# Six streams of phases, and an order of its own for each of four engines

## What was changed

`TURNS` becomes four strings, one for each of TensorE, VectorE, ScalarE and GpSimd; SP goes by TensorE's. The banks are dealt out in TensorE's order. The phases themselves, their instructions and their waits are the same, but for the bank that each product has and so whom it waits for.

```diff
-TURNS = ("b2 t m3 t b2 m b2 m b t m b t b m3 b6 m2 a3 b m2 a m2 b2 s b2 a b a m b s b a m s a s2 a2 m s2 b s b2 s a2 m b3 m3 b2 a "
...
+TURNS = {
+    "tensor": ("b2 t m t m b4 m p m b2 t b5 m b2 m a b m2 b a m a b a m b2 s a m b m3 b a2 m a m a m s a t s m s p "
...
+    "vector": ("b2 t m t m b m b5 m t p b3 m b t b3 m2 b3 a m a m a2 m b2 a s m3 a m2 b m a m a2 s a s m s m s m s "
...
-        merged, left = [], {s: list(p) for s, p in phases.items()}
-        for turn in TURNS.split():
...
+        def in_turns(turns):
+
+            merged, left = [], {s: list(p) for s, p in phases.items()}
+            for turn in turns.split():
+                s = STREAMS[turn[0]]
+                for _ in range(int(turn[1:] or 1)):
+                    merged.append((s, left[s].pop(0)))
+            assert not any(left.values()), left
+            return merged
+
+        merged = {engine: in_turns(turns) for engine, turns in TURNS.items()}
...
-        for s, phase in merged:
+        for s, phase in merged["tensor"]:
             for key in fills.get((s, phase), ()):
...
-        def both(streams, begin):
+        def both(engine, streams, begin):
...
-                for s, phase in merged:
+                for s, phase in merged[engine]:
                     if s in now and now[s] == phase:
```

More of the change, by code:

```diff
@@ L22 @@
 STREAMS = {"p": "pre", "m": "mid", "s": "second", "b": "back", "a": "att", "t": "tail"}
-TURNS = ("b2 t m3 t b2 m b2 m b t m b t b m3 b6 m2 a3 b m2 a m2 b2 s b2 a b a m b s b a m s a s2 a2 m s2 b s b2 s a2 m b3 m3 b2 a "
-         "m a m s m b2 a b m a b m a m b m a2 m a3 m a m a m a p m2 a m2 a m a m b p m2 b2 m b2 m b p m a4 m p a m a p m a2 p2 a "
-         "p a")
+TURNS = {
[12 rows of a table added]
+}
 AHEAD = {"pre": 2, "mid": 1, "second": 1, "back": 0, "att": 0, "tail": -1}
@@ L454, in tail_stream @@
                 sp.dma_start(out[b].rearrange("(t p) f -> p t f", p=P), h_sb[:]).then_inc(stored, 16)
-            both({"pre": pre_stream, "mid": mid_stream, "tail": tail_stream}, begin)
+            both("tensor", {"pre": pre_stream, "mid": mid_stream, "tail": tail_stream}, begin)
             sp.wait_ge(stored, 16 * B)
@@ L552, in tail_stream @@
                 root(b, 4)
-            both({"pre": pre_stream, "mid": mid_stream, "back": back_stream, "att": att_stream, "tail": tail_stream}, begin)
+            both("gpsimd", {"pre": pre_stream, "mid": mid_stream, "back": back_stream, "att": att_stream,
+                             "tail": tail_stream}, begin)
         @block.tensor
@@ L858, in att_stream @@
                     last.then_inc(filled(key), 1)
-            both({"pre": pre_stream, "mid": mid_stream, "second": second_stream, "back": back_stream,
+            both("tensor", {"pre": pre_stream, "mid": mid_stream, "second": second_stream, "back": back_stream,
                   "att": att_stream}, begin)
@@ L1000, in att_stream @@
                     drain(b, f"f{m}", fs_t[:, m, :], ACT.Relu, bias=fb1_c[:, m:m + 1])
-            both({"pre": pre_stream, "mid": mid_stream, "second": second_stream, "back": back_stream,
+            both("scalar", {"pre": pre_stream, "mid": mid_stream, "second": second_stream, "back": back_stream,
                   "att": att_stream}, begin)
@@ L1371, in tail_stream @@
                 norm(b, 4, "b", h_sb, h_sb, "norm_b", lambda t: (4, t))
-            both({"pre": pre_stream, "mid": mid_stream, "second": second_stream, "back": back_stream,
+            both("vector", {"pre": pre_stream, "mid": mid_stream, "second": second_stream, "back": back_stream,
                   "att": att_stream, "tail": tail_stream}, begin)
```

## What the kernel has to compute

```python
x = _layernorm(x + _L0_gnn_ref(x, adj, ...))  # graph attention, 1 head: softmax(leaky(f_i + f_j), masked) @ h
x = _layernorm(x + _L1_gnn_ref(x, adj, ...))  # 8-head attention with q, k, v, masked softmax, output product
x = _layernorm(x + _L2_gnn_ref(x, adj, ...))  # messages: deg * (x Wi + b) + adj @ (x Wj)
x = _layernorm(x + _L3_gnn_ref(x, adj, ...))  # 4 graph-attention heads + elu, one more over them, 2-layer net, norm
```

## Baseline

| | |
|---|---|
| three runs | 2962.87, 2958.54, 2961.26 us, median 2961.26 |
| the profiled execution | 2961.92 us, its span 2960.1 |
| busy in the span | TensorE 87%, its weight loads 63%, VectorE 68%, ScalarE 37%, GpSimd 26% |
| mean granted TensorE clock | 0.933 of full speed |
| DMA | 38.92 MB, mean 13 GB/s |

### Profiler output for the unedited kernel

One profiled execution on the slowest core, in us unless ns is written; L12 is line 12 of the kernel. 1 busy time (PEld: TensorE's weight loads), 2 busy tenths in 40 slices (PEclk: granted clock), 3 DMA queues, 4 the chain that ended last, 5 costly groups with the idle time before them and its releaser, 6 DMA issues. The chain is left out here.

```text
span 2960.1 us, 48908 instructions
## 1 busy us (share of the span) xinstructions
PE 2573.2 (87%) x18308; PEld 1877.1 (63%) x18308; DVE 2020.4 (68%) x5474; ACT 1082.8 (37%) x2017; POOL 770.7 (26%) x640
## 2 busy tenths in 40 slices
PE   5789889898989989889898889989889898989976
PEld 3465757666576665757666576665757666576664
DVE  5775866848577585866849577584866849577473
ACT  1234343333434334343333524334343333524331
POOL 1021422213232231412213232231412213232231
PEclk8889999999999999999999999999999999999997
DMA  5000000000000000000000000000000000000000
GB/s 165 8 8 1 22 1 15 8 8 15 1 15 8 15 8 1 22 1 15 8 8 15 1 15 8 15 8 1 22 1 15 8 8 15 1 8 8 1 8 8
DMA packets 30632, 38.92 MB, mean 13 GB/s; under 512 B 2624, under 2 KB 24000, under 8 KB 30400
## 3 DMA queue, kind: packets, MB, share of 16 engines
q1 hardware_dynamic: 30400, 35.79, 4.0%
HBM read 25.30 MB, written 8.39 MB: 11 GB/s over the span
## 5 line engine op out<-in xcount | busy, mean ns | idle before, releaser
L503 POOL TENSOR_TENSOR exp_b<-exp_b,edge_t 128x512 int32<-128x512 int32 x320 | 402.7, 1277 | 1123.6 <-ACT exp_b L894 1122.7
L641 PE MATMUL bank<-vals_b,exp_b 128*128 128x257 f32 x2560 | 626.1, 392 | 41.3 <-POOL exp_b L503 26.3
L641 PEld LDWEIGHTS bank<-vals_b,exp_b 128*128 128x128 f32 x2560 | 472.0, 192 | 171.7 <-POOL exp_b L503 50.7
L894 ACT ACTIVATE exp_b<-exp_b,vals_b 128x512 f32<-128x512 f32 x320 | 224.2, 724 | 419.8 <-DVE exp_b L1154 419.8
L1167 DVE CUSTOM_DVE_ANT_0 bank<-bank,edge_bias 128x512 f32<-128x512 f32 x512 | 338.2, 721 | 10.8 <-PE bank L659 10.5
L984 ACT ACTIVATE h_sb<-bank,rden_g_b 128x256 f32<-128x256 f32 x320 | 151.5, 474 | 525.0 <-DVE rden_g_b L1330 525.0
L1136 DVE CUSTOM_DVE_ANT_0 picked<-bank,edge_bias 128x512 bf16<-128x512 f32 x384 | 241.6, 684 | 93.6 <-PE bank L611 93.4
L928 ACT ACTIVATE exp_a<-bank 128x512 f32<-128x512 f32 x512 | 263.0, 601 | 89.6 <-PE bank L717 89.6
L1322 DVE TENSOR_SCALAR h_sb<-h_sb 128x256 f32<-128x256 f32 x320 | 107.8, 337 | 219.3 <-ACT h_sb L984 219.3
L491 POOL TENSOR_TENSOR rstd_a<-var_eps_a,neg_half 128x4 f32<-128x4 f32 x48 | 50.8, 1059 | 749.4 <-DVE var_eps_a L1102 749.4
L875 ACT ACTIVATE vals_b<-bank 128x512 f32<-128x512 f32 (+2 forms) x224 | 105.9, 481 | 371.4 <-PE bank L837 282.3
(11 more groups left out here) (174 smaller groups left out, 4851.0 us busy)
## 6 DMA issues: line engine op xcount, KB each, us to landing
x_t<-in_x_t SPq DMA_DIRECT2D x16, 512.0 KB, 3.8
xa<-in_x SPq DMA_DIRECT2D x16, 512.0 KB, 4.0
out<-h_sb SPq DMA_DIRECT2D x16, 512.0 KB, 2.9
edge_tiles<-xb SPq DMA_DIRECT2D x16, 128.0 KB, 6.0
exp_b<-in_adj SPq DMA_DIRECT2D x1, 1024.0 KB, 7.7
edge_t<-in_adj_t SPq DMA_DIRECT2D x1, 1024.0 KB, 10.0
wo_sb<-in_L_gnn_W_out SPq DMA_DIRECT2D x1, 1024.0 KB, 8.3
ht_all<-in_L_gnn_W_heads SPq DMA_DIRECT2D x8, 128.0 KB, 5.1
```

What stands on the lines that cost most here:

```text
L503: pool.tensor_tensor(high_exp(idx, j).bitcast(I32), high_exp(idx, j).bitcast(I32), edge_t[:, j, :], ALU.mult)\
L641: last = pe.matmul(bank(key)[:, i * width:(i + 1) * width], high_exp(idx, c)[:, t * P:(t + 1) * P], vals[:, c, 0:width], start=c == 0, sto ...
L894: act.activation(high_exp(idx, j), high_exp(idx, j), ACT.Exp, bias=f_and_g(idx)[2][:, j:j + 1])\
```

## Expected

VectorE was taken to pace the step's first half, TensorE the second. Terms -6.9 - 4.5 + 1.5 + 2.0 = -7.9 us a step, fifteen steps -119: 2843 us; own range 2804 to 2879, stated range 2755 to 2955.

## Measured

The kernel now needs 6.1% less time.

The changed kernel takes 2779.0 us (median of 4 runs, 2777.7 to 2780.3) against 2960.5 of the kernel before beside it: ratio 0.9387, 95% interval 0.937 to 0.9403, 181.5 us less. The forecast was 119 less (2843). The stated range (2755 to 2955) holds the time; the forecast's own range (2804 to 2879) does not, and rival 2 had named 2777.

What follows compares the result with a forecast made beforehand.

Steps and rivals of the forecast that it cites:

- rival 2: All the TensorE work moved into the first half finds room there: -12.3 us a step, 2777 us; chance 0.15.
- the two waits of the earlier trace rows: TensorE's largest waits: x1 transposes on VectorE's normalised xa, 72.6 us, and scores on ScalarE's exponentials, 65.1 us over the run.
- The scores stall: Second half, scores of head group 1 waiting on late exponentials: -3.9 idle, -3.0 clock, -6.9 us a step; possibly 0.
- TensorE work moved: pv, scores and h0 moved under VectorE's half: 8.9 us leaves the second half, half counted as won, -4.5 a step.
- the wh that I had set against it: One wh product on TensorE going behind the last row maxima, subtracted as 1.6 us from the moved work.
- The start: Start of the step: VectorE idle +3.4 us, norm0 -1.9, together +1.5 a step; TensorE waits 5.6 instead of 4.3.
- Norm0: Four VectorE instructions at the step's start, freed of GpSimd's addition by the port-lock rule: 3.27 to about 1.4 us.
- cover: VectorE work during q0's way through TensorE and ScalarE: one summand, norm4 and a set of mask rows, 5.1 us.
- The end: End of the step: new waits at the next step's x3 and the second half's other waits, +2.0 us a step.
- The signs on the waits and on norm0: Scores' wait on exponentials under 15 us, xa transposes' nearly gone, spread products' largest at 50 or more; norm0 about 1.4.
- Rival 1: The first half stretches one for one with the moved work: -3.4 us a step, 2911 us; chance 0.22.
- Rival 3: Start of the step: xt_lo comes too late for q0, VectorE idles, TensorE slows: +6.1 a step, 3053 us; chance 0.13.

Runs made afterwards that it cites:

- experiment 2: The changed kernel with scores (0,2), (0,3) and pv (0,1) to (0,3) put back behind the last row maxima, on(0) and these scores' exponentials following: 3022.5 us.
- experiment 8: The kernel before with pv (0,0) to (0,3) and scores (0,2), (0,3) moved among the last row maxima, their exponentials and on(0) earlier: 2960.9 us.
- experiment 11: The kernel of Experiment 5 with the next batch's first-layer summands 2 and 3 moved earlier, so GpSimd is done before norm2: 2735.8 us.
- Experiment 5: The changed kernel with norm4 behind the drains of q0 on VectorE and GpSimd's addition of bo behind the cuts of head 1: 2736.4 us.

## Afterwards

### Why the prediction came out as it did

*Direction and bounds.* What bounds each half, and that the two waits of the earlier trace rows would go, held. The size did not: -7.9 us a step against -12.8.

*The scores stall (-6.9).* In the whole change it came: 65.1 us to 1.7, and the second half's clock to 1.00. The reason given, ScalarE's queue, is only a part: alone it cost 3.6 us a step, with VectorE's order it won 3.3. The bound of 0 for the case that another exponential is late was too good: the late one was an elu's, and it held up VectorE and the transposes.

*TensorE work moved (-4.5), the term that missed most.* By the windows, TensorE's work in the second half, its clock's loss taken off, fell from 93.7 - 3.0 = 90.7 to 79.1 us, 11.6 instead of 8.9. Of the difference 1.6 is the wh that I had set against it: wh(3,0) ends ahead of the last maxima in both kernels; the other 1.1 has no term. The step that failed is the half that I let the first half give back: it is no property of that work, which was free in the new order (experiment 2) and worth nothing in the old one (experiment 8).

*The start (+1.5).* Norm0 came as worked out (1.38). Of the waits, g3's was 3.49 with its second part, against 2.1, the top row's 1.81 against 2.2, and q0's 1.3 did not come. In its place stands the 3.46 at head 1's top row, since norm4, which I had counted as cover, ran beside GpSimd: the rule that I had used for norm0 was not applied to what took its place. The start alone costs 2.9 a step.

*The end (+2.0).* It did not come: the second half's waits other than the scores' were 4.2 us and are 4.3 together.

*The sum.* Second half: -11.6 - 3.0 (clock) - 3.8 (idle) = -18.4, where the terms made -13.8. First half: +5.3 in the mean, where they made +5.9 (half of 8.9, and 1.5). It is 3.2 us more of VectorE's work (norm4 +3.2, two summands +1.5, norm0 -1.9) and 1.6 more idle in the step read, not half of the moved work: that the two numbers lie close is luck. TensorE lost less to the clock there too, which I had left as it was: 0.93 against 0.90 in the mean of the steps (0.96 against 0.91 in the two read). Run-in and run-out, taken at 0, cost 9.1.

*What would show it.* The signs on the waits and on norm0 came. The first half (74 to 79 us) and the rest (near 92) did not: they are 81.6 and 83.3 in the mean, and the recorded numbers did not follow from the terms, which made 81.5 and 88.0. Single steps reached 82.8 in the first half, past the 82 at which I called myself wrong, and the time still fell.

*Rivals.* Rival 2 (2777) has the measured time by luck: its step, 12.3, kept +1.5 and +2.0 and no growth of the first half; the real first half grew by 5.3, the second lost more, and the 9.1 us of run-in and run-out make up for the rest. Rival 1 is what happens when the work moves without the other orders. Rival 3 did not occur: q0 waits for nothing.

### What to carry to other kernels

A new order is not a sum of moves: one and the same move was worth 0 alone, -3.3 us a step became 0 beside another, and taking one back cost more than the whole gain. To split such a change, cut it across in program order, take each part's worth as that behind the parts ahead of it, and ask of each block that is moved under another engine's work what that engine does in the gaps it makes. Where a product waits for several banks, take all their emptiers from the deal and not the one that the profile names; and when an instruction is freed of a slow neighbour, look at what now stands beside that neighbour.

### What the runs showed of the hardware

Some of VectorE's instructions on SBUF alone stretch beside GpSimd, large ones and small ones: four of 128x256 from 1.37 to 4.59 us, some of 128x4 from 0.16 to 1.19. Those that read a bank kept 0.69, and the statistics of a norm, which read one tensor of SBUF, kept their 0.75 for two (experiment 11, VectorE and then GpSimd):

```profile
1445.24 0.75 DVE L1109 BATCH_NORM_STATS2 stats_a<-o_t 128x6 f32<-128x256 f32 x2
```

```profile
1444.45 3.77 POOL L517 TENSOR_TENSOR exp_a<-exp_a,edge_t 128x512 int32<-128x512 int32 x3 [4.15 <-ACT exp_a L909]
```

The Trainium skill (SBUF — State Buffer, "Who interferes with whom") says that a VectorE instruction with two inputs in SBUF contends with a GpSimd one that reads it, and one with at most one such input does not, outside certain modes. The trace agrees: the two on four columns that took 1.19 read two SBUF operands each, and the statistics read one. Norm4 reads one tensor as well and stretched; in which mode it ran no run here shows. Experiment 5, which takes GpSimd away from norm4 and from the mask rows, shows the price: 2.8 us a step.

A wait of TensorE does not always cost the clock. Windows of the kernel after: behind the 3.28 us at g3 and behind the 3.46 us at head 1's top row, both in the eighth step, then at the same top row in the ninth step, with TensorE's timeline there.

```profile
1326.16:1333.00 6.84, 4.82 (x31) 4.34 (x32) 6.54 (x27) 0.88 (x2) 0.88 (x1) 0.50 0.00 0
1344.70:1351.00 6.30, 6.23 (x41) 5.15 (x42) 4.98 (x12) 2.38 (x5) 1.27 (x1) 1.00 0.00 0
1507.10:1513.90 6.80, 5.43 (x28) 5.46 (x28) 4.61 (x14) 1.07 (x2) 0.00 (x0) 0.50 0.10 34
```

```profile
1508.47 0.58 PE L628 MATMUL bank<-ident_b,top_f 128*128 128x128 bf16 x4 [3.47 <-DVE top_f L1161]
```

In the eighth step the shorter wait was followed by half clock, 1.2 GHz, for 6.84 us, the longer one by full clock. In the ninth the same instructions ran ahead of the top row and the wait is as long, 3.47 us, but half clock set in before it ended. Of the seven steps in which this wait is 3.45 to 3.49 us, two kept full clock and five did not, so neither the wait's length nor the instructions ahead of it tell which; what does is open. The Trainium skill (TensorE: Matmul & The Clock Gate, "HAM oscillation — how this bites in real kernels") has an idle TensorE put back to half rate; the wait at g3 and the ninth step's agree, the eighth step's at the top row shows that a wait of that length need not be followed by it.
